# First attention: stacks of q and k over all 128 rows instead of two halves of 64

### Which function is being tuned?

```python
x = L0_attn_x                                   # (4, 1024, 128)
xn = _layernorm(x, axis=-1)
x = x + first_attention(xn) + six_local_layers(xn)

# first_attention: 16 heads of 8
q = (x @ w_q.T).reshape(B, S, 16, 8); k, v alike; q, k = rope(q), rope(k)
scores = jnp.einsum('bqhd,bkhd->bhqk', q, k) / math.sqrt(d)
coefs = jax.nn.softmax(scores, axis=-1)
coefs = jnp.where(causal[None, None], coefs, 0.0)   # masked after the softmax
out = jnp.einsum('bhqk,bkhd->bqhd', coefs, v)
return out @ w_o.T
# six_local_layers: 6 times a local attention (window 32, 16 heads of 64) and a gated feed-forward
```

### Which lines change?

Every head gets a stack over all 128 rows: parts in rows 0 to 47, the shift in row 96, zeros of q against ones of k in the rest. The stacks take twice the columns. A product for the maxima reads rows 0 to 95 and one for the scores all 128, where it was 48 and 64 rows. The scores of two heads are no longer interleaved by chunk, and maxima are made in plain order. Stack transfers take four heads each instead of two; for the first two groups SyncE issues those of q and ScalarE those of k. GpSimd clears the values' buffers first and then the stacks, as 32-bit words (one word of k holds two bf16 ones).

```diff
--- before.py
+++ after.py
@@ -24,8 +24,8 @@
 SCALE_A = 1.0 / float(np.sqrt(DA))
 TERMS_Q = [0, 0, 1, 1, 0, 2]
 TERMS_K = [0, 1, 0, 1, 2, 0]
-SHIFT_ROW = len(TERMS_Q) * 8
-HALF_ROWS = 64
+SHIFT_ROW = 96
+TWO_ONES = 1.0 + 0x3F80 / 2.0 ** 23
 EPS = 1e-5
 
 
@@ -118,11 +118,6 @@
 def head(g, i):
 
     return NG * i + g
-
-
-def stack_place(g, i):
-
-    return i % 2 * HALF_ROWS, i // 2 * NG + g
 
 
 def raw_source(k, part, w_qk, w_v):
@@ -197,8 +192,8 @@
         work = sb("a_work", [P, 3 * 2 * S])
         dev = work[:, 0:KT * D].rearrange("p (t d) -> p t d", t=KT)
         cos_part, sin_part, rest = (work[:, n * 2 * S:(n + 1) * 2 * S].rearrange("p (k n) -> p k n", k=2) for n in range(3))
-        qs = sb("a_qstack", [P, HA // 2 * W], BF16)
-        ks = sb("a_kstack", [P, HA // 2 * S], BF16)
+        qs = sb("a_qstack", [P, HA * W], BF16)
+        ks = sb("a_kstack", [P, HA * S], BF16)
         halfmax = sb("a_halfmax", [P, MAXIMA, KC])
         negm = sb("a_negm", [P, MAXIMA])
         negmt = sb("a_negmt", [MAXIMA, P], BF16)
@@ -212,7 +207,7 @@
         chunks = lambda t: t[:, :].rearrange("p (c n) -> p c n", c=C)[:, :, 0:CHA]
 
         const_in, rope_in, w_in, x_in = sem("a_const_in"), sem("a_rope_in"), sem("a_w_in"), [sem("a_x_in0"), sem("a_x_in1")]
-        eps_set, zeroed, ones_set, idle_set = sem("a_eps_set"), sem("a_zeroed"), sem("a_ones_set"), sem("a_idle_set")
+        eps_set, zeroed, values_zeroed, ones_set, idle_set = sem("a_eps_set"), sem("a_zeroed"), sem("a_values_zeroed"), sem("a_ones_set"), sem("a_idle_set")
         mean_scaled = sem("a_mean_scaled")
         summed, centred, lnvar_done, rstd_done, xn_ready = (sem(n) for n in ("a_summed", "a_centred", "a_lnvar_done", "a_rstd_done", "a_xn_ready"))
         half_of = lambda part: slice(part * KT // 2, (part + 1) * KT // 2)
@@ -228,16 +223,14 @@
         m_in = sem("a_m_in")
         scored, exped, masked, valued = sem("a_scored"), sem("a_exped"), sem("a_masked"), sem("a_valued")
         acc_taken = sem("a_acc_taken")
-        NDMA_STACK = 16 * 2 * 2 * len(TERMS_Q)
-        NDMA_SHIFT = 16 * (GROUP + 2)
+        NDMA_STACK = 16 * 2 * len(TERMS_Q)
+        NDMA_SHIFT = 16 * (GROUP + 1)
 
 
 
 
 
         GUARD = MAXIMA * KC
-        MAX_ORDER = [(FULL * i + block) * KC + c for pair in range(0, GROUP, 2) for block in range(FULL)
-                     for c in range(KC) for i in (pair, pair + 1)] + [(MAXIMA - 1) * KC + c for c in range(KC)]
         MAXIMA_IN = (9, 5, 5, 5, 5, 5, 4, 4), (6, 5, 5, 5, 5, 4, 4, 4), (5, 5, 4, 4, 4, 0, 0, 0), (0,) * KT
         TURN_STEP = 6, 5, 5
         EIGHTHS = (0, 3), (3, 5), (5, 6), (6, 7), (7, 8)
@@ -246,7 +239,7 @@
 
             first = sum(map(sum, MAXIMA_IN[0:g])) + sum(MAXIMA_IN[g][0:kt])
             lo, hi = (first + MAXIMA_IN[g][kt] * eighths // 8 for eighths in EIGHTHS[part])
-            return [("max", n // GUARD + 1, MAX_ORDER[n % GUARD]) for n in range(lo, hi)]
+            return [("max", n // GUARD + 1, n % GUARD) for n in range(lo, hi)]
 
         def g_order():
             steps = [("turn", 0, 0)]
@@ -277,26 +270,23 @@
             quad, hd = divmod(n, GROUP)
             return (FULL * hd + quad // KC, quad % KC) if n < GROUP * FULL * KC else (MAXIMA - 1, n % KC)
 
-        def part_to_stacks(queue, part, g, b):
+        shift = qs[SHIFT_ROW:SHIFT_ROW + 1, :].rearrange("a (i g n) -> a g i n", g=NG, n=W)
+
+        def part_to_stack(queue, part, g, side):
 
             queue.wait_ge(parts_out[part], 32)
-            for stack, side, terms, n in ((qs, 0, TERMS_Q, W), (ks, 1, TERMS_K, S)):
-                for t in range(len(terms)):
-                    if terms[t] == part:
-                        at = b * HALF_ROWS + DA * t
-                        rows = stack[at:at + DA, :].rearrange("r (j g n) -> r g j n", g=NG, n=n)
-                        src = part_scr[side, part, :, 0:n].rearrange("(j b g r) n -> r b g j n", b=2, g=NG, r=DA)
-                        queue.dma_start(rows[:, g], src[:, b, g]).then_inc(stacks_in[g], 16)
-
-        def shifts(queue, g, b):
+            stack, terms, n = ((qs, TERMS_Q, W), (ks, TERMS_K, S))[side]
+            for t in range(len(terms)):
+                if terms[t] == part:
+                    rows = stack[DA * t:DA * t + DA, :].rearrange("r (h n) -> r h n", h=HA)
+                    src = part_scr[side, part, :, 0:n].rearrange("(h r) n -> r h n", r=DA)
+                    queue.dma_start(rows[:, g:HA:NG, :], src[:, g:HA:NG, :]).then_inc(stacks_in[g], 16)
+
+        def shifts(queue, g, heads):
 
             queue.wait_ge(m_ready, g + 1)
-            at = b * HALF_ROWS + SHIFT_ROW
-            shift = qs[at:at + 1, :].rearrange("a (j g n) -> a g j n", g=NG, n=W)[:, g]
-            own = negmt[GROUP * FULL:MAXIMA, :].rearrange("a (j b n) -> a b j n", b=2, n=OWN)
-            for i in range(b, GROUP, 2):
-                queue.dma_start(shift[:, i // 2, 0:FULL * P], negmt[FULL * i:FULL * (i + 1), :]).then_inc(m_in, 16)
-            queue.dma_start(shift[:, :, FULL * P:W], own[:, b]).then_inc(m_in, 16)
+            for i in heads:
+                queue.dma_start(shift[:, g, i, 0:FULL * P], negmt[FULL * i:FULL * (i + 1), :]).then_inc(m_in, 16)
 
         def sync(sp, load_next):
             tokens = x.rearrange("(t p) d -> p t d", p=P)
@@ -314,33 +304,35 @@
 
             for part in range(3):
                 part_to_dram(part)
-                part_to_stacks(sp, part, 0, 0)
+                part_to_stack(sp, part, 0, 0)
             for part in range(3):
-                part_to_stacks(sp, part, 1, 0)
-
+                part_to_stack(sp, part, 1, 0)
             for g in range(NG):
-                for b in range(1 if g == 0 else 2):
-                    shifts(sp, g, b)
+                if g == 0:
+                    shifts(sp, 0, range(0, GROUP // 2))
+                else:
+                    shifts(sp, g, range(GROUP))
+                sp.dma_start(shift[:, g, :, FULL * P:W], negmt[GROUP * FULL:MAXIMA, :]).then_inc(m_in, 16)
                 if g == 0:
                     for later in range(2, NG):
                         for part in range(3):
-                            for b in range(2):
-                                part_to_stacks(sp, part, later, b)
+                            for side in range(2):
+                                part_to_stack(sp, part, later, side)
                     load_next()
 
         def gpsimd(pool, split_low):
             nc.gpsimd.memset(epsc[:, :], EPS).then_inc(eps_set, 1)
             nc.gpsimd.memset(idle_in[:, :], 0.0).then_inc(idle_set, 1)
-            nc.gpsimd.memset(qs[:, :], 0.0).then_inc(zeroed, 1)
-            nc.gpsimd.memset(ks[:, :], 1.0).then_inc(zeroed, 1)
             nc.gpsimd.memset(vs[:, :, :, :], 0.0)
             nc.gpsimd.memset(vmix[:, :, :], 0.0)
-            nc.gpsimd.memset(den_only[:, :], 0.0).then_inc(zeroed, 1)
-            pool.wait_ge(zeroed, 3)
+            nc.gpsimd.memset(den_only[:, :], 0.0).then_inc(values_zeroed, 1)
+            pool.wait_ge(values_zeroed, 1)
 
             nc.gpsimd.memset(vs[:, :, :, DA:DA + 1], 1.0)
             nc.gpsimd.memset(vmix[:, :, DA:DA + 1], 1.0)
             nc.gpsimd.memset(den_only[:, DA:DA + 1], 1.0).then_inc(ones_set, 1)
+            nc.gpsimd.memset(qs[:, :].bitcast(F32), 0.0).then_inc(zeroed, 1)
+            nc.gpsimd.memset(ks[:, :].bitcast(F32), TWO_ONES).then_inc(zeroed, 1)
             for step in range(2):
                 for side, n in ((0, W), (1, S)):
                     pool.wait_ge(split, 2 * step + side + 1)
@@ -459,8 +451,8 @@
 
             for g in range(2):
                 for part in range(3):
-                    part_to_stacks(act, part, g, 1)
-            shifts(act, 0, 1)
+                    part_to_stack(act, part, g, 1)
+            shifts(act, 0, range(GROUP // 2, GROUP))
 
             def take_acc(g):
                 act.wait_ge(valued, (g + 1) * KT)
@@ -506,34 +498,31 @@
                 if what == "max":
                     t, c = i // KC, i % KC
                     for hd in range(GROUP) if t == MAXIMA - 1 else (t // FULL,):
-                        at, h = stack_place(g, hd)
+                        h = head(g, hd)
                         rows, q0 = (slice(hd * OWN, (hd + 1) * OWN), FULL * P) if t == MAXIMA - 1 else (slice(0, P), t % FULL * P)
-                        last = nc.tensor.matmul(gbank(n)[rows, :], qs[at:at + SHIFT_ROW, h * W + q0:h * W + q0 + rows.stop - rows.start],
-                                                ks[at:at + SHIFT_ROW, h * S + c * BANK:h * S + (c + 1) * BANK], start=True, stop=True,
+                        last = nc.tensor.matmul(gbank(n)[rows, :], qs[0:SHIFT_ROW, h * W + q0:h * W + q0 + rows.stop - rows.start],
+                                                ks[0:SHIFT_ROW, h * S + c * BANK:h * S + (c + 1) * BANK], start=True, stop=True,
                                                 skip_group_check=True)
                     last.then_inc(g_filled, 1)
```

(31 more changed lines are left out.)

### Where does the old version spend its time?

How to read it: one execution, slowest core, us unless ns; L and a number is a source line. 1 busy time by engine, 2 the same in 40 slices (tenths; PEclk the granted TensorE clock), 3 DMA queues, 4 the chain that set the end, 5 groups by cost and what they waited for, 6 DMA issues and landing times.

```text
span 821.0 us, 30613 instructions; the slowest of 8 cores (804.1 to 821.0 us)
## 1 busy us (share of the span) xinstructions
PE 730.9 (89%) x10536; PEld 446.0 (54%) x10537; DVE 579.5 (71%) x993; ACT 568.4 (69%) x1149; POOL 363.2 (44%) x334
## 2 busy tenths in 40 slices
PE   4889999888998999989999899898989898989976
PEld 2223333235565665656666566565656665556653
DVE  4967776208887886878768977777977666766843
ACT  3315555777788786887867878788777777568733
POOL 8212213434574444554526455365453634534340
PEclk9557788889999999999989999999999999799979
DMA  4227000017565464654536645465554745325510
GB/s 109 91 57 226 6 1 4 27 37 220 169 189 154 131 188 116 194 166 128 164 110 173 188 130 154 131 190 166 141 154 119 210 117 151 100 76 166 138 48 14
DMA packets 91037, 103.64 MB, mean 126 GB/s; under 512 B 11268, under 2 KB 80900, under 8 KB 90628
## 3 DMA queue, kind: packets, MB, share of 16 engines
q1 hardware_dynamic: 90292, 101.09, 43.9%
q10 hardware_dynamic: 596, 0.61, 0.3%
HBM read 24.06 MB, written 1.55 MB: 31 GB/s over the span
## 4 chain that ended last, share of the span: by engine, by line
PE 65%; issue 9%; DVE 8%; ACT 7%; DMA 5%; SPq 4%; POOL 1%; DVEq 0%; ACTq 0%; POOLq 0%
PE pqk L1308 10%; PE pattn L1387 7%; PE pscore L1359 6%; PE py L1398 6%; PE pqk L1338 5%; PE a_pacc L569 5%; PE a_pG L511 3%; DMA rinv<-rinvc 3%; PE pattn L1372 3%; PE px L1443 2%; PE a_pS L532 2%; PE pqk L1406 2%; PE px L1406 2%; PE px L1422 2%; PE pscore L1351 2%
## 5 line engine op out<-in xcount | busy, mean ns | idle before, releaser
L929 POOL TENSOR_TENSOR prob<-prob,rec 128x320 f32<-128x320 f32 (+2 forms) x96 | 105.0, 1094 | 294.2 <-DVE rec L1046 294.2
L925 POOL TENSOR_TENSOR rot<-rot,swp 128x640 f32<-128x640 f32 (+5 forms) x96 | 145.5, 1515 | 14.8 <-DVE swp L1010 14.8
L1010 DVE TENSOR_TENSOR rot<-raw,table 128x640 f32<-128x640 f32 (+5 forms) x96 | 101.5, 1057 | 31.8 <-ACT raw L1184 31.8
L479 ACT ACTIVATE a_work<-a_pS 128x544 f32<-128x544 f32 x118 | 67.9, 623 | 65.5 <-PE a_pS L532 64.9
L1021 DVE SCALAR_TENSOR_TENSOR qkn<-rinv,rot 128x640 f32<-128x640 f32 (+5 forms) x96 | 86.7, 904 | 28.3 <-DMA rinv<-rinvc 26.0
L1192 ACT ACTIVATE lnss<-pqk,epsc 128x320 f32<-128x320 f32 (+5 forms) x96 | 50.2, 523 | 79.1 <-PE pqk L1338 78.2
L1028 DVE TENSOR_REDUCE negm<-pscore 128x5 f32<-128x320 f32 (+2 forms) x96 | 46.0, 480 | 68.9 <-PE pscore L1359 68.0
L1308 PE MATMUL pqk<-x_high,wqk_high 128*128 128x320 f32 (+5 forms) x192 | 78.9, 411 | 15.0 <-DVE x_low L962 11.9
L412 DVE TENSOR_REDUCE a_halfmax<-a_pG 128x1 f32<-128x512 f32 x102 | 67.9, 688 | 24.9 <-PE a_pG L511 22.8
L1010 DVE TENSOR_TENSOR swp<-swp,table 128x640 f32<-128x640 f32 (+5 forms) x96 | 78.8, 821 | 5.4 <-DMA swp<-raw 5.3
L1398 PE MATMUL py<-ot,wo 128*128 128x320 f32 (+4 forms) x192 | 79.2, 496 | 0.8 <-ACT ot L1218 0.8
(11 more groups left out here) (163 smaller groups left out, 1582.9 us busy)
## 6 DMA issues: line engine op xcount, KB each, us to landing
swp<-raw SPq DMA_DIRECT2D x112, 160.0 KB, 2.2
rinv<-rinvc SPq DMA_DIRECT2D x112, 160.0 KB, 2.8
vb<-va SPq DMA_DIRECT2D x52, 192.0 KB, 2.7
raw_w<-in_w_qk SPq DMA_DIRECT2D x48, 128.0 KB, 2.4
vb<-va SPq DMA_DIRECT2D x32, 128.0 KB, 2.3
raw_w<-in_w_v SPq DMA_DIRECT2D x24, 128.0 KB, 2.5
wo<-in_w_oB SPq DMA_DIRECT2D x24, 128.0 KB
swp<-raw SPq DMA_DIRECT2D x16, 192.0 KB, 2.9
```

The lines of the kernel that those rows point to most:

```text
L479: nc.scalar.activation(prob[:, n % NPROB, :].rearrange("p (c n) -> p c n", c=C), chunks(score_tile(n)), ACT.Exp, scale=SCALE_A).then_inc(e ...
L925: nc.gpsimd.tensor_tensor(rot[:, u % 2, :, 0:n], rot[:, u % 2, :, 0:n], swp[:, u % 2, :, 0:n], ALU.add).then_inc(rotated, 1)
L929: nc.gpsimd.tensor_tensor(prob_view(u), prob_view(u), by_column(rec, u), ALU.mult).then_inc(prob_ready, 1)
L1010: nc.vector.tensor_tensor(dst[:, u % 2, :, 0:n], src[:, u % 2, :, 0:n], table[:, which:4:2, lo:hi], ALU.mult).then_inc(done, 1)
```

### What were the times without the change?

| | |
|---|---|
| kernel, median of 3 runs | 822.25 us (821.52 to 822.7) |
| profiled execution, its own time | 822.53 us |
| span of its slowest core (core 0) | 821.0 us |
| spans of the eight cores | 804.1 to 821.0 us |
| mean granted clock of the cores | 0.919 (core 0) to 0.961 (core 4) |
| busy on core 0: PE, DVE, ACT, POOL | 730.9, 579.5, 568.4, 363.2 us |
| clears of the q and k stacks (GpSimd) | 3.73 and 6.93 us, from 1.55 to 12.1 us |
| first write of the parts to DRAM starts at | 18.83 us |

### Did it help?

The kernel now needs 0.9% less time.

The kernel took 815.03 us (median of 4 runs, 812.45 to 826.93) against 821.88 us before (4 runs, 819.65 to 822.7). On a second chip, with 12 runs after and 23 before, it was 812.6 against 821.59 us and again 0.991 (0.9877 to 0.9943), that is 7.4 us by the ratio and 9.0 us by the medians.

What follows compares the result with a forecast made beforehand. The prediction took TensorE as nearly full in the first attention's score loop (41.51 of 45 us on core 0). For the slowest core its terms summed to +7 -2.5 -7 -3 = -5.5 us, giving 817 us, range 806 to 832.

Steps and rivals of the forecast that it cites:

- Lost pairing: First attention's score loop: paired score products no longer run side by side, 15 us of streams, partly hidden; charged 6 to 8 us.
- A head's products together: Score loop: ScalarE can begin on a head while the former head's tile is still being read; returns 2 to 3 us.
- A shorter start at half clock: Start of the score loop: products over all rows shorten the time at half clock by some 3 us.
- 0.81 to 1.00 on the slow cores: Score loop after its start: products over all rows bring the slow cores' granted clock to 1.00; 7 us won.
- Clears, stack transfers, shifts: Clears, stack transfers and shifts end off the path or as before; no gain or loss.
- The other side, 830 us: Score loop: clock stays at 0.81 and lost pairing costs 8 to 10 us, giving 830 us; any slower result had 0.36.

### Why was the prediction right, and which of its terms were not?

The kernel was forecast at 817 us, 5.5 us below before, and took 815.03 us; by the ratio of 0.991 it gained 7.4 us. The direction, the place and the two mechanisms (a higher clock, and a head's products together) held. That the sum came so close is in part luck: the loss was charged too high, and 7 us of gain were put on a step that was not shown.

Two terms are used below. Half stacks are the old layout, with one head in rows 0 to 63 and another in rows 64 to 127. The first and the last copy are the copies of the first and the last group's accumulator out of PSUM; the last one marks the end of the changed loop.

**The main cause.** Two things carry the gain, about half each. Products over all the rows hold TensorE's clock up where it had lain at half: with the old half stacks and only the new order of products the kernel took 817.49 us at a mean granted clock of 0.950, with full rows as well 812.6 us at 0.962 (before: 821.59 us, 0.951). And making a head's two products one after the other, instead of alternating heads, gives 4.1 us by itself by the medians (3.1 us by the ratio of 0.9962, interval 0.9934 to 0.999). Full rows in the old order gained too: 819.53 us against 824.3 us before beside it, ratio 0.9946 (0.9893 to 0.9999). That the rows are needed, and the layout, the clears and the transfers that came with them do not carry the gain, is shown by the new kernel with its products cut back to 64 and 48 rows: 881.71 us against 824.3 us before, at half clock from 60 to 150 us on every core.

**Lost pairing, +6 to +8 us.** Too high, as far as can be told. The prediction said that two heads no longer stream side by side, 15 us of streams, half of it hidden. Compared at the full clock and from the first group's end to the last's, full rows cost 83.4 against 79.6 us in the old order (+3.8) and 77.9 against 76.8 us in the new one (+1.1). These are single cores of one profile each, and they leave out the first group. TensorE's busy time between the copies rose by more, from 69.06 to 76.09 us in the old order and from 69.38 to 72.69 us in the new one, so part of the longer streams fell into time in which it used to wait. The sum counted only pairs of score products; before, a product for the maxima could also run beside one for the scores (on core 4 both began at 120.91 us), and that overlap is gone as well.

**A head's products together, -2 to -3 us.** Right for half stacks (79.6 to 76.8 us, -2.8), too small for full rows (83.4 to 77.9 us, -5.5). The reason was half told. The prediction had ScalarE start sooner, and between the copies its wait for scores fell from 24.6 to 19.4 us with full rows, but only from 20.7 to 19.3 us with half stacks. The trace also shows TensorE standing still behind the other head's unread tile: 4.4 us in 17 waits on core 4 before, 0.7 us in one wait with the new order alone, and 0.4 us in one wait after.

**A shorter start at half clock, -3 us.** Right: the first copy came from 93.1 to 89.6 us in the mean of the cores. It did so with full rows in the old order too (89.4 us), and not with the new order on half stacks (94.2 us). So by these means what the rows gain is gained up to here, and what the order gains comes behind it.

**0.81 to 1.00 on the slow cores, -7 us.** This step is the weakest. In the profile of before the 0.81 was real: core 0 needed 85.2 us between the first and the last copy, core 4 at 1.00 needed 79.6 us. In the profile after, no core shows it. But the half stacks with the new order did not lie at it either: in two profiles no core was below 0.92 from 105 to 150 us. And in the execution of 826.93 us of the kernel after, with full rows, cores 2 and 3 had a mean clock of 0.921 and 0.922 over the whole kernel, as core 0 had 0.919 before. So it was not shown that the rows lift it. Nor is it needed for the gain: on the second chip no core of the 23 runs before was below 0.932, and the ratio was the same 0.991. What the rows were seen to end are the stretches at 0.50, which on the slower cores reach past 75 us. What sets the 0.81 stays open.

**Clears, stack transfers, shifts: nothing.** They did not gain: with them in place and narrow products the kernel was 57 us slower. That they cost nothing was not measured by itself. On core 0 the chain ahead of the loop is no shorter: the transposed maxima were cast at 47.85 us, after 46.72 us before.

**The other side, 830 us.** It needed a clock that stays down with full rows; in the profile it did not. By the prediction's own terms a lost pairing of 8 to 10 us, less 2.5 us for the order and 3 us for the start, gives 825 to 827 us; for 830 us the shorter start has to be gone as well.

### What carries over to other kernels?

When TensorE is at its low clock although it is busy all the time, look at how many rows of the array its products cover: the added zero rows cost a single product no time (276 ns over 64 rows, 278 ns over 128), and here the clock was 0.50 with products over 48 and 64 rows, none of them side by side, and 0.93 to 1.00 from 60 us on with 96 and 128. What they cost is the overlap of two products in different halves, here 1 to 4 us, and two half-height products side by side did not hold the clock as well. Check it by narrowing the products of the wide kernel, not only by widening the narrow one. And in an engine that runs in order, put the products that complete one tile together, ahead of any that must wait for another tile.

### What did the runs show of the hardware?

**A third level of the clock.** On core 0 before no score product was shorter than 295 ns, and the median was 309 ns, where a core at 1.00 has 272 and 276; the 0.81 is a level of its own between 1.2 and 2.4 GHz, and not a mean of stretches at either. The Trainium skill, page "TensorE: Matmul & The Clock Gate", section "Seeing it yourself", tells of a limiter that takes a whole die to 13/16 of the clock once three of its cores run dense matmuls. The value agrees (0.81). The reach does not: from 105 to 150 us cores 0 and 1 had 0.81 and cores 2 and 3 of the same die 1.00.

**A narrow product ahead of a wide one.** Weight loads (PEld) and products of the kernel after (core 3), then of the same kernel with the products for the maxima cut to 48 rows and those for the scores left at 128 (core 6), both at 1.00:

```profile
121.23 0.10 PEld L503 LDWEIGHTS a_pG<-a_kstack,a_qstack 96*128 96x128 bf16 x1 [0.22 <-issue]
121.23 0.39 PE L503 MATMUL a_pG<-a_kstack,a_qstack 96*128 96x512 bf16 x1
121.25 0.57 PEld L523 LDWEIGHTS a_pS<-a_qstack,a_kstack 128*128 128x128 bf16 x4
121.46 0.65 PE L523 MATMUL a_pS<-a_qstack,a_kstack 128*128 128x272 bf16 x4
```

```profile
120.80 0.09 PEld L503 LDWEIGHTS a_pG<-a_kstack,a_qstack 48*128 48x128 bf16 x1
120.81 0.39 PE L503 MATMUL a_pG<-a_kstack,a_qstack 48*128 48x512 bf16 x1
121.12 0.35 PEld L523 LDWEIGHTS a_pS<-a_qstack,a_kstack 128*128 128x128 bf16 x4 [0.23 <-issue]
121.12 0.64 PE L523 MATMUL a_pS<-a_qstack,a_kstack 128*128 128x272 bf16 x4
```

After the 96-row product the load for the score products begins 0.02 us later and hides behind it, and they start 0.23 us after it. After the 48-row product the load begins only 0.31 us later, with the score products themselves. It is no single case: in 20 such places of core 6 between 105 and 150 us the load began 0.31 to 0.33 us after the narrow product, and in 19 of 20 places of core 3 between 90 and 130 us it began at most 0.03 us after the 96-row product. With 120 products for maxima this is the likely, not a tested, reason why narrow maxima left TensorE fuller (44.46 of 45 us busy from 105 to 150 us, against 42.28); between the first and last copy core 6 took 81.5 us (99.8 to 181.3), the kernel after 77.9.
